# A two-layer vision tower on one core: attention contexts taken transposed from 48-column head slots, values spread by DMA, distances on quarter row tiles

**Profile.** How to read it: one execution, slowest core, us unless ns; L and a number is a source line. 1 busy time by engine, 2 the same in 40 slices (tenths; PEclk the granted TensorE clock), 3 DMA queues, 4 the chain that set the end, 5 groups by cost and what they waited for, 6 DMA issues and landing times.

```text
span 1066.0 us, 17822 instructions
## 1 busy us (share of the span) xinstructions
PE 898.1 (84%) x6072; PEld 704.7 (66%) x6073; DVE 488.5 (46%) x1205; ACT 357.8 (34%) x841; POOL 239.9 (23%) x374
## 2 busy tenths in 40 slices
PE   5577999999998777979979796999999988799920
PEld 3455788887786553868868654778888775377710
DVE  3333677777776453010111113677677654211135
ACT  0223555555554220222222421464554541021100
POOL 0121222222221134000000012232332113500075
PEclk9789999999997677899989997999999986899965
DMA  5844444434430222042142540000000001234431
GB/s 208 253 143 122 109 123 121 121 96 121 121 84 2 84 79 63 30 140 89 39 166 71 182 144 26 10 18 9 13 13 6 1 2 34 75 123 154 153 89 52
DMA packets 74673, 92.95 MB, mean 87 GB/s; under 512 B 53160, under 2 KB 58712, under 8 KB 71844
## 3 DMA queue, kind: packets, MB, share of 16 engines
q1 hardware_dynamic: 68948, 65.87, 21.0%
q0 software_dynamic: 5376, 12.87, 3.9%
q10 hardware_dynamic: 304, 13.63, 3.5%
HBM read 68.76 MB, written 38.39 MB: 101 GB/s over the span
## 4 chain that ended last, share of the span: by engine, by line
PE 62%; DVE 12%; issue 9%; DMA 6%; ACT 5%; POOL 3%; SPq 2%; DVEq 1%; POOLq 0%; ACTq 0%
PE banks L565 7%; PE banks L828 6%; PE banks L816 6%; PE banks L576 5%; PE banks L587 4%; PE banks L868 4%; PE banks L609 4%; PE banks L876 3%; PE banks L629 3%; PE banks L914 3%; PE banks L638 2%; PE banks L598 2%; PE banks L939 2%; PE banks L620 2%; PE banks L549 1%
## 5 line engine op out<-in xcount | busy, mean ns | idle before, releaser
L828 PE MATMUL banks<-sb_x_T,sb_w_up 128*128 128x256 f32 (+1 forms) x448 | 100.4, 359 | 15.0 <-issue 15.0
L1237 ACT ACTIVATE sb_mid<-banks,sb_b_up 128x256 f32<-128x256 f32 x112 | 52.8, 474 | 142.0 <-PE banks L828 142.0
L828 PEld LDWEIGHTS banks<-sb_x_T,sb_w_up 128*128 128x128 f32 x448 | 80.9, 200 | 28.9 <-issue 18.7
L816 PE MATMUL banks<-sb_w_dn,sb_mid 128*128 128x256 f32 x368 | 97.0, 384 | 0.0
L1811 DVE TENSOR_SCALAR sb_x_T<-banks,sb_cols 128x256 f32<-128x256 f32 x30 | 14.9, 538 | 159.8 <-issue 150.1
L816 PEld LDWEIGHTS banks<-sb_w_dn,sb_mid 128*128 128x128 f32 x368 | 67.3, 192 | 7.4
L549 PE MATMUL banks<-sb_mats 128*128 128x512 f32 (+1 forms) x142 | 68.9, 631 | 0.0
L576 PE MATMUL banks<-sb_mats,sb_causal_pT 128*111 128x256 f32 x264 | 64.6, 396 | 0.0
L576 PEld LDWEIGHTS banks<-sb_mats,sb_causal_pT 128*111 128x111 f32 x264 | 47.4, 184 | 12.2 <-issue 1.7
L2097 POOL DMA_DIRECT2D XS_dram<-sb_y_rows x14 | 10.1, 719 | 200.4 <-DVE sb_y_rows L1825 200.4
L2073 POOL DMA_INDIRECT XS_dram<-sb_SRC,sb_slot x44 | 42.2, 960 | 40.9 <-issue 40.9
(11 more groups left out here) (299 smaller groups left out, 1810.5 us busy)
## 6 DMA issues: line engine op xcount, KB each, us to landing
sb_w_up<-in_e_w SPq DMA_DIRECT2D x8, 1024.0 KB, 5.3
sb_w_dn<-in_e_w SPq DMA_DIRECT2D x8, 1024.0 KB, 7.6
scratch_k<-sb_mid SPq DMA_DIRECT2D x11, 511.0 KB, 3.3
scratch_q<-sb_mid SPq DMA_DIRECT2D x11, 511.0 KB, 3.5
sb_w_up<-in_g_w SPq DMA_DIRECT2D x8, 512.0 KB, 4.4
sb_w_dn<-in_g_w SPq DMA_DIRECT2D x8, 512.0 KB, 5.2
sb_x_rows<-XS_dram SPq DMA_DIRECT2D x15, 256.0 KB, 2.8
sb_x_rows<-in_xT SPq DMA_DIRECT2D x11, 333.0 KB, 2.9
```

The costliest lines, as they stand in the source:

```text
L816: return nc.tensor.matmul(bank[5 + t][:, 0:E], mid[:, f, t * TILE:(t + 1) * TILE], w_dn[b][:, f * E:(f + 1) * E], start=(f == 0), stop=(f ...
L828: last = nc.tensor.matmul(bank[f % RING][:, 0:n * TILE], w_up[b][:, at:at + 128], x_T[:, c, 0:n * TILE], start=(c == 0), stop=(c == CT - 1))
L1237: nc.scalar.activation(mids[0][:, f, :], bank[f % RING][:, 0:STEP], ACT.Gelu, bias=b_up[b][:, f:f + 1])\
```

**Old kernel.**

- time, median of three runs: 1067.69 us
- time of the profiled execution, its span: 1067.69 us, 1066.0 us
- TensorE busy, of the span: 898.1 us (84%)
- VectorE, ScalarE, GpSimd busy: 488.5, 357.8, 239.9 us
- layer 0: first 133 us (turns 0 to 3, with the constants' loads), TensorE busy: 92.3 us
- layer 0: one steady turn (VectorE begins the same subtraction at 210.80 and at 238.19 us): 27.4 us
- layer 1: 800 to 853 us, TensorE busy, VectorE busy: 51.72 us, 35.70 us
- after the last matmul of the last expert (1008.65 us): 57.4 us

**Reference program.**

```
h = concat(cls, patches @ W + b)                       # (32, 37, 256)
# layer 0, "rel": attention with relative distances
scores = (q @ k.T + rel_q + rel_k) / 4                 # rel_q[l,r] = q[l] . emb[l-r+M-1], rel_k[l,r] = k[r] . emb[l-r+M-1]
h = h + LN(softmax(scores) @ v @ Wo + bo + LN(h))
# layer 0, "causal": attention with a causal mask, then experts (256 -> 1024 -> 256, erf gelu)
a = softmax(mask(q @ k.T / 4)) @ v @ Wo + bo + x;  h = h + experts(LN(a)) + a
# layer 1, "cos": linear attention, q and k of unit length
h = h + (q @ k.T / 37**sigmoid(m)) @ v @ Wo + bo
# layer 1, "gqa": attention with 4 key heads, then experts (256 -> 512 -> 256) with a capacity per expert
s = rms(x + softmax(q @ k.T / 4) @ v @ Wo + bo) * n1;  h = h + rms(s + experts(s)) * n2
```

**Modification.**

- Heads go in eight chunks of two, each head in a slot of 48 columns (37 used, the rest zero), so a chunk has 96 rows. The probabilities take eight transposes in place of six.
- The contexts are computed transposed at once: the values (96 x 32) are the stationary operand, the transposed probabilities (96 x 37) move, and four chunks write to four column tiles of 32. The transposes of contexts and their copies (`transpose_ctx`, `ctx_out`) go.
- In layer 0 the values are projected once per group, copied by ScalarE into rows with zeros in the other head's place, written to DRAM and read back into the 96-row form by DMA; VectorE's masks and ScalarE's three copies go. In layer 1 the values are projected per image as before, from two copies.
- The distances use four row tiles of 32 in place of two of 64, all 73 distances in one matmul of 146 columns. Their second half moves behind the rel contexts.
- At the end the groups are added in spans of 5, 4 and 2 in place of 4, 4 and 3; the sum of squares moves from VectorE to ScalarE, and the multiplication by the weights from GpSimd to VectorE.

```diff
--- before.py
+++ after.py
@@ -25,8 +25,6 @@
...
-HPC = 3
-CHUNKS = -(-HEADS // HPC)
+QUARTERS = 4
+ROWS32 = 128 // QUARTERS
+H32 = ROWS32 // HD
+HPC = 2
+PITCH = 48
+CK = HPC * PITCH
+CHUNKS = HEADS // HPC
+V_ROWS = 128
 EXPERTS = 8
 F0, F1 = 1024, 512
 CAPACITY = int(1.25 * IMAGES * SEQ * 2 / EXPERTS)
 LAST_REAL = (IMAGES - (GROUPS - 1) * PER) * SEQ
 TILE = 128
 PARTS = 3
+V_MOVES = 16 * (1 + HPC)
 CHUNK = PARTS * TILE
 WIDE = 2
 STEP = WIDE * TILE
@@ -55,7 +59,8 @@
...
 
 FILL = 1
 FAR = 2 ** 20
@@ -84,8 +89,8 @@
 
         ident = sb("ident", [128, 128])
...
+        def in_banks(q, k, v, v2, s_first, pT, cT, o, x):
+
+            rows_ = TOK if v2 is None else CK
+            return dict(q_psum=q, k_psum=k, v_psum=v[0:rows_, 0:E if v2 is None else 2 * E],
+                        v2_psum=None if v2 is None else v2[0:rows_, 0:E], first=s_first, pT_psum=pT,
+                        cT_psum=cT[:, 0:CT * TOK], o_psum=o, in_psum=x)
 
         W2 = CT * TOK
         BANKS = dict(
-            rel=in_banks(bank[1][:, 0:W2], bank[1][:, W2:2 * W2], bank[3], bank[6], 1, (bank[2], bank[4]),
-                         (bank[7][:, 0:E], bank[7][:, E:2 * E]), bank[5], bank[5], bank[3][:, 0:W2]),
-            causal=in_banks(bank[5][:, 0:W2], bank[5][:, W2:2 * W2], bank[0], bank[7], 5, (bank[4], bank[7]),
-                            (bank[0][:, 0:E], bank[0][:, E:2 * E]), bank[0], bank[2], bank[6][:, 0:W2]),
-            gqa=in_banks(bank[5][:, 0:W2], bank[6][:, 0:W2], bank[4], bank[3], 5, (bank[7], bank[6]),
-                         (bank[1], bank[2]), bank[1], bank[2], bank[0][:, E:E + W2]))
+            rel=in_banks(bank[1][:, 0:W2], bank[1][:, W2:2 * W2], bank[3], None, 1, (bank[2], bank[4]), bank[7], bank[5],
+                         bank[3][:, 0:W2]),
+            causal=in_banks(bank[5][:, 0:W2], bank[5][:, W2:2 * W2], bank[0], None, 5, (bank[4], bank[7]), bank[0], bank[2],
+                            bank[6][:, 0:W2]),
+            gqa=in_banks(bank[5][:, 0:W2], bank[6][:, 0:W2], bank[4], bank[3], 5, (bank[7], bank[6]), bank[1], bank[2],
+                         bank[0][:, E:E + W2]))
         DISTANCE_BANKS = (4, 6, 0, 4)
+        DIST = CT * H32
 
         def attention(tag, same_buffers=None):
             L = dict(tag=tag, at=0, **BANKS[tag])
...
                 else:
                     L[n] = sb(f"{tag}_{n}", shape)
 
...
+
         tokens_psum = bank[3][0:TOK, 0:E]
 
 
@@ -256,7 +270,7 @@
...
+            def values_through(L, n):
+
+                kept, before_, written = n + 1, V_MOVES * n, V_MOVES * n + 16
+                after(sp, L["s_v_moved"], before_, V_MOVES * GROUPS)
+                sp.sem_inc(s_idle, 1)
+                sp.wait_ge(L["s_v2"], kept)
+                sp.dma_start(L["v_dram"][0:PAD, :], L["v2"]).then_inc(L["s_v_moved"], 16)
+                sp.wait_ge(L["s_v_moved"], written)
+                after(sp, L["s_cT_psum"], n)
+                d = L["v_dram"]
+                for r in range(HPC):
+                    own = bass.AP(tensor=d.tensor, offset=d.offset + r * E,
+                                  ap=[[HPC * E, PITCH], [SEQ * HPC * E, PER], [1, E]])
+                    sp.dma_start(L["vB"][r * PITCH:(r + 1) * PITCH, :, :], own).then_inc(L["s_v_moved"], 16)
+
+            def first_layer(n, last=False, r0=True, f3=True):
+                if r0 and not last:
+                    next_patches(n)
+                if f3:
+                    values_through(a2, n - 3)
+                if r0:
+                    relative_block(n)
+                    values_through(a1, n)
+
...
                                                     start=(c == 0), stop=(c == CT - 1))
                 last.then_inc(L["s_qk_psum"], 1)
 
+            def project_once(L, n, p):
+
+                for c in range(CT):
+                    last = nc.tensor.matmul(L["v_psum"], L["xT"][:, c, :], mat(f"{p}_Wv", c), start=(c == 0), stop=(c == CT - 1))
+                last.then_inc(L["s_v_psum"], 1)
+
             def project_values(L, n, p):
 
-                pe.wait_ge(L["s_x3"], L["at"] + n + 1)
+                pe.wait_ge(L["s_x2"], n + 1)
                 for j in range(PER):
                     dst = (L["v_psum"][:, j * E:(j + 1) * E] if j < 2 else L["v2_psum"])
                     for c in range(CT):
-                        last = nc.tensor.matmul(dst, L["x3"][:, c, j, :], mat(f"{p}_Wv", c), start=(c == 0), stop=(c == CT - 1))
+                        last = nc.tensor.matmul(dst, L["x2"][:, c, j, :], mat(f"{p}_Wv", c), start=(c == 0), stop=(c == CT - 1))
                 last.then_inc(L["s_v_psum"], 1)
 
             def scores(L, n):
@@ -582,9 +634,9 @@
                     pe.wait_ge(L["s_kB"], CT * (L["at"] + n) + c + 1)
                     for j in range(PER):
                         for g in range(HALVES):
-                            dst = banks8[0:TOK, L["first"] + g, 0:SEQ * HC].rearrange("p (k h) -> p k h", h=HC)
+                            dst = banks8[0:TOK, L["first"] + g, 0:SEQ * HC].rearrange("p (k t c h) -> p c k t h", t=2, c=CT, h=H32)
...
                 pe.wait_ge(L["s_probs"], L["at"] + n + 1)
                 for t in range(CHUNKS):
-                    w = min(HPC * SEQ, HS - t * HPC * SEQ)
-                    dst = L["pT_psum"][t // 3][0:w, (t % 3) * TOK:(t % 3 + 1) * TOK]
-                    last = nc.tensor.transpose(dst, L["pr"][:, t * HPC * SEQ:t * HPC * SEQ + w], ident[0:TOK, 0:TOK])
+                    dst = L["pT_psum"][t // 4][0:CK, (t % 4) * TOK:(t % 4 + 1) * TOK]
+                    last = nc.tensor.transpose(dst, L["pr"][:, t * CK:(t + 1) * CK], ident[0:TOK, 0:TOK])
                 last.then_inc(L["s_pT_psum"], 1)
 
             def contexts(L, n):
+
                 pe.wait_ge(L["s_pT"], L["at"] + n + 1)
-                for pair in ((0, 1), (2,)):
-                    for t in range(CHUNKS):
-                        h = min(HPC, HEADS - t * HPC)
-                        at = t * HPC * HD
...
-                            last = nc.tensor.matmul(L["c_psum"][j // 2][top:top + SEQ, at:at + h * HD],
-                                                    L["pT"][0:h * SEQ, t, j * SEQ:(j + 1) * SEQ],
-                                                    L["vB"][0:h * SEQ, j, at:at + h * HD],
+                wide_ = HPC * HD
+                for c in range(CT):
+                    for j in range(PER):
+                        for i in range(CHUNKS // CT):
+                            t = c * (CHUNKS // CT) + i
+                            at = c * TOK + j * SEQ
+                            last = nc.tensor.matmul(L["cT_psum"][i * wide_:(i + 1) * wide_, at:at + SEQ],
+                                                    L["vB"][0:CK, j, t * wide_:(t + 1) * wide_],
+                                                    L["pT"][:, t, j * SEQ:(j + 1) * SEQ],
                                                     start=True, stop=True, skip_group_check=True)
-                last.then_inc(L["s_c_psum"], 1)
-
-            def transpose_ctx(L, n):
-                pe.wait_ge(L["s_cx"], L["at"] + n + 1)
-                carry_pe(L["cT_psum"])
-                for c in range(CT):
-                    at = c * PER * COL
-                    nc.tensor.transpose(L["cT_psum"][:, at:at + PAIR], L["cx"][:, 0, c * 128:(c + 1) * 128],
-                                        ident[0:PAIR, 0:PAIR])
-                    last = nc.tensor.transpose(L["cT_psum"][:, at + 2 * COL:at + 2 * COL + SEQ],
-                                               L["cx"][0:SEQ, 1, c * 128:(c + 1) * 128], ident[0:SEQ, 0:SEQ])
                 last.then_inc(L["s_cT_psum"], 1)
...
 
                 pe.wait_ge(s_patch, 16 * (n + 1))
-                after(pe, a1["s_vB"], n)
+                after(pe, a1["s_v2"], n)
                 for k in range(PK):
                     last = nc.tensor.matmul(tokens_psum, patches[:, k, :], wtok[:, k, :],
...
                 last.then_inc(s_tok, 1)
 
-            def distances(n):
-
-                for i, (x, table) in enumerate(((a1["kT"], relk), (a1["qT"], relq))):
-                    for part in range(2):
-                        u = 2 * i + part
-                        lo, hi = REL_CUTS[part], REL_CUTS[part + 1]
-                        if u == 0:
-                            pe.wait_ge(a1["s_kT"], CT * (n + 1))
-                            after(pe, a1["s_pT"], n)
-                            after(pe, a2["s_shifted"], n - 2)
-                        if u == 1:
-                            after(pe, a2["s_vB"], n - 2)
-                        if u == 2:
-                            pe.wait_ge(a1["s_qT"], n + 1)
-                        if u == 3:
-                            pe.wait_ge(s_qe, 4 * n + 1)
-                        for c in range(CT):
-                            for g in range(HALVES):
-                                dst = banks8[0:TOK, DISTANCE_BANKS[u] + g, 0:(hi - lo) * HC]
-                                rows_ = slice(g * ROWS64, (g + 1) * ROWS64)
```

(216 more changed lines are left out.)

158 lines of the change are left out of this document (85 added, 73 removed).

**Effect.** Faster: a run takes 3.3% less time than it did.

| | before | after |
|---|---|---|
| time, median (lowest to highest) | 1069.1 us (1062.39 to 1071.02) | 1031.87 us (1030.03 to 1036.58) |
| ratio, 95% interval | | 0.9669 (0.9615 to 0.9724) |
| profiled execution, its span | 1067.69 us, 1066.0 us | 1031.56 us, 1029.9 us |
| TensorE, VectorE, ScalarE, GpSimd busy | 898.1, 488.5, 357.8, 239.9 us | 810.0, 459.7, 336.1, 233.7 us |

The kernel is 37 us faster by the medians and 36.1 us by the two profiled spans; 1016 us was predicted. TensorE's busy time fell by 88 us, more than twice what the kernel gained.

A forecast was written before the change was run, and what follows sets the result against it. TensorE was taken to bound the turns of both layers; savings of 33 us in layer 0's seven steady turns, 5 in first turns and drain, 9 in layer 1 and 5 at the end made 52 us: 1016 us, 8 in 10 between 996 and 1038.

The forecast's parts named there:

- The step from TensorE's work to the length of a turn in layer 0: Layer 0's steady turns: TensorE sets the pace, so less work there gives turns of 22.5 us, 4.7 us less; seven save 33 us.
- one new stall: Layer 0 turn: rel contexts behind the first half of the distances wait for two evictions of 0.67 us, about 1.7 us.
- TensorE's 20.5 us: Layer 0 steady turn: TensorE's work falls from 26.55 us to about 20.5 us after savings and added instructions.
- A value projection: Layer 0 turn: it costs 2.8 us and a third of it stays, so both attentions give back 3.7 us.
- The distances: Layer 0 turn: 2.8 us on TensorE may become 1.5 us with four row tiles, 1.3 us back.
- The contexts: Layer 0 turn: 48 instructions in place of 36 at about 0.041 us each, 0.3 us more per attention, 0.6 us.
- In layer 1: Layer 1 turns: only the transposes go, 1.3 us less 0.5 us, so 0.8 us a turn, 9 us.
- The first four turns and the drain: Layer 0's first four turns, bound by loads and latencies, and its drain save about 5 us together.
- The end: Kernel's end: GpSimd's multiplications leave the chain, VectorE takes over adds and two passes per group; about 5 us saved.
- The rival on the slow side: Values' DRAM trip in SyncE's queue makes contexts wait 4 us or more beyond savings each turn: 1085 us; slower chance 0.03.

**Why the prediction was too low by 16 us.**

The change was predicted at 1016 us and measured at 1031.87 us, from 1069.1 us. The side and the range held. The step from TensorE's work to the length of a turn in layer 0 failed: the turn was to fall from 27.2 to 22.5 us and stayed at 27.3.

**The main cause.** Three stretches gained: 21.4 us in layer 1, where TensorE is busy 96% of the time; 12.4 us in the drain of layer 0, where little overlaps; 9.1 us at the end. With small losses elsewhere 36 us are left. Layer 0's seven steady turns gained 0.3 us in place of 33, though TensorE's work in a turn fell from 26.55 to 22.4 us, because the turn is held by two rings of waits (a ring is a chain from a value of one group to the same value of the next). One goes through ScalarE and VectorE and takes 27.3 us, of which about 1.6 us are due to a low TensorE clock. The other is the distances' trip through DRAM, of 25.4 us.

**The first ring goes through ScalarE.** The prediction counted one new stall, of 1.7 us, for the rel contexts behind two evictions of distances, and took the turn as TensorE's 20.5 us plus that and small change, 22.5 us. The stall came at 1.6 us. But behind it lay more: ScalarE copies the contexts, then two more pieces of distances, and only then computes the causal exponentials, for which VectorE waited 2.4 us; the probabilities, transposes, causal contexts and rel scores followed in series, up to the rel hidden rows, for which VectorE waited another 1.05 us. Moving the exponentials ahead, and a transfer of zeros out of the way, took the kernel from 1031.9 to 1010.9 us; moving the transfer alone took it to 1026.4. The remaining 15.5 us need the exponentials' new place. The amount of TensorE's work did not hold the turn: with 5.6 us of matmuls of no use put into the gaps of each turn, it was 26.8 us, 0.5 us shorter.

**The clock is a link of this ring.** The prediction held the clock constant. Soon behind its first wait for ScalarE TensorE was granted 0.56 of 2.4 GHz for 3.6 us, and again in the rel scores, which took 3.19 us where the same 24 instructions take 1.77 us at the full clock. With matmuls put into the gaps the clock stayed at 1.00; the turn fell by 0.5 us net, as the filler itself delayed the ring by 1.1 us. The low clock therefore costs about 1.6 us a turn, an estimate from these rows. A trace of the kernel with only its end put back, whose layer 0 is the changed kernel's, bears it out: the two turns whose rel scores ran at the full clock took 25.3 and 26.0 us, the others 26.7 to 27.8. With both moves all rel scores took 1.77 us, so of the 1.7 us that a turn gained, 1.4 came by way of the clock. That the waits bring the clock down is shown only in part: with the waits filled it never fell, but in one turn with the same waits it didn't fall either.

**It wasn't the distances' trip through DRAM, but that is next.** With the distances left out of the rel scores, so that VectorE never waited for them, the turn was 27.28 us, unchanged. With the exponentials and the zeros both moved, GpSimd waited 2.3 to 3.6 us a turn for the distances and the turn stopped at 25.2 us. The ring can be added up in the changed kernel's trace: from issuing the first write of distances (200.89 us) to the end of GpSimd's sum (213.42 us) 12.5 us, from the rel hidden rows to that write 8.95 us, from the rel scores back to the hidden rows at least 3.95 us, 25.4 us in all. In the kernel before the same sum gives 26.6 us, in a turn of 27.4 us. That was there to be read: unless this ring got shorter, a turn could lose 0.8 us of the predicted 4.7, and as it came out 2.0 us. For seven turns that is 14 us in place of 33, and the prediction would have been 1035 us. That this lies 3 us from the measured time is partly luck, as the turns gained nothing and other terms were too small.

**A third coupling kept easy repairs from working.** With the exponentials alone moved, the kernel took 1056.9 us, 25 us longer than the changed one. ScalarE started the zeros (1.3 MB) sooner, just as SyncE issued its reads of distances: that issue took 7.78 us in place of 2.16 us, and GpSimd waited 9.2 us. The trace shows both transfers on the same stretch, and with the zeros moved the issue takes 2.1 us. The Trainium skill, "DMA: Bandwidth & Descriptors", section "Issuing engines are not separate DMA queues", says that transfers started by different engines run on the same 16 DMA engines and interleave. The trace agrees with that as far as it goes: 7.78 us beside the other engine's transfer, 2.1 us apart from it.

**The terms.** Most were near, and went unpaid in layer 0. A value projection was to save 1.85 us per attention and saved 1.7. The distances were to cost 1.5 us a turn, a guess that no row gave, and cost 1.54. TensorE's 20.5 us should have been 20.15 by the prediction's own terms; in the one turn that ran wholly at the full clock it was busy 19.49 us. The contexts were the mis-sized term: 48 instructions at 0.041 us, 2.0 us per attention, were predicted and 0.63 to 0.65 us measured, 13 ns each. That the tiles' order matters was measured by changing only it: six in a row on one column tile cost 31 ns each and the kernel took 22.6 us more. The Trainium skill, "TensorEngine Tiling (Array Packing)", section "Key Properties", states that different tiles can execute weight loads and matmuls in parallel; the trace agrees, with 13 ns against 31 ns. In layer 1 this term is paid in full: the steady turn went from 19.42 to 18.11 us, 1.3 us where 0.8 was predicted. Ten turns there took 183.2 us in place of 203.2. The 7 us beyond ten times 1.3 come from five turns of 20.9 to 22.1 us in the profiled execution of before, with a granted clock of 0.73 to 0.92, against two slow ones after; whether the change took these dips away is not shown.

**Drain and end.** The first four turns and the drain were put at 5 us together and gave 9.9: 12.4 us in the drain, where the last causal group takes 6.0 us from transposes to addition in place of 10.2, less 2.5 us lost at the start. The end was put at 5 us and gave 9.1 us; with its form of before put back, the kernel took 9.9 us more. On the other side 5.1 us were lost behind layer 1's turns, and the prediction had no term for that. 3.7 of them lie where the last group's hidden rows waited for GpSimd, which had a batch of ten scatters of 1.25 us each ahead of them and reached it later than TensorE did its part (15.0 us from the projection to the rows in place of 11.3). So the forecast came as near as 16 us because terms that were too small, in layer 1, drain and end, made up for half of the 33 us that layer 0's turns did not give; the range held by that luck.

**The rival on the slow side** was that the values' trip through DRAM would make the contexts wait 4 us in each turn, for 1085 us; by the prediction's own terms that wait would give about 1077 us. In the changed kernel the contexts never waited for the values: what ended their waits was ScalarE's copy of distances and of probabilities.

**Left open:** why the first turns are 2.5 us later, and whether that is more than chance. In the trace of the kernel with only its end put back, the same layer 0 came 7.4 us later still, and the load of an expert's weights that starts at 42.0 us before and 44.9 us after started at 50.8 us. Open too is why the clock stayed up in two of the turns told above.

**What to carry to other kernels.**

When the busiest engine (26.55 of 27 us here) is relieved, the turn falls only to the next ring: before summing savings, follow each recurring value once round the loop, through all engines and transfers, and add its steps up; here that gave 26.6 us against a turn of 27.4. Look also at what the new waits do to the clock: about 1.6 us a turn here. Where an in-order engine serves two chains, see whose work stands ahead of whose, and see which transfers of other engines will fall together once it runs sooner: one reordering cost 25 us alone and gave 15.5 us once a 1.3 MB transfer had been moved. A stretch where an engine is busy 96% of the time, and a drain where little overlaps, paid their savings.

**What the runs showed of the hardware.**

- Small matmuls on four column tiles in turn (96 rows, 32 columns, 37 moving) cost 13 ns each in a dense stretch; six in a row on one tile cost 31 ns each. A single one shows about 200 ns in both cases, so the mean of one tells nothing of this.
- Issuing six reads on SyncE took 2.1 us alone and 7.78 us beside a transfer of 1.3 MB that ScalarE had started.
- 24 instructions of the rel scores took 1.77 us at the full clock and 3.19 us where the clock was 0.56. Filling TensorE's waits with matmuls kept the granted clock at 1.00 in place of 0.87 through seven turns, and gained 0.5 us net in 27.3, as the filler stood ahead of work that was waited for and cost 1.1 us there.
- One and the same layer 0 ran at turns of 25.3 us (clock 1.00) and of 27.8 us within one execution, with the same instructions in the same order.
